# Two layers' norms applied as factors after raw tokens are turned, in a fused two-layer transformer kernel

## The chip, the cores and the metric

The kernel runs on one core of a Trainium2 chip. The metric is the device time of one execution in microseconds, as the median of three runs of the same build. The trace is of one profiled execution; its engines are TensorE (PE, with its weight loads as PEld), VectorE (DVE), ScalarE (ACT), GpSimd (POOL) and SyncE (SP), which issues the transfers.

## What is computed

Two transformer layers on 2 x 512 tokens of width 128, each an attention over a short context (77 rows) and a feed-forward part, each with a layer norm before and a residual after. All is float32. The change touches the second layer alone (`_L1`).

```python
def _layernorm(x, axis=-1, eps=1e-05):
    m = jnp.mean(x, axis=axis, keepdims=True)
    v = jnp.var(x, axis=axis, keepdims=True)
    return (x - m) / jnp.sqrt(v + eps)
...
    def _L1_xattn_ref(x, mem_seq, mem_mask, rms_scale, q_w, kv_w, out_w):
        xn = _rmsnorm(x, rms_scale)
        mn = _rmsnorm(mem_seq, rms_scale)
        q = jnp.einsum('BTD,NDH->BTNH', xn, q_w)
        ...
        q = _apply_rope(q, q_pos) * HEAD_DIM ** (-0.5)
        k = _apply_rope(k, k_pos)
        logits = jnp.einsum('BTKGH,BSKH->BKGTS', q, k, preferred_element_type=jnp.float32)
        masked = jnp.where(mem_mask[:, None, None, None, :], logits, MASK_FILL)
        probs = jax.nn.softmax(masked, axis=-1).astype(x.dtype)
        ...
    def _L1_ffn_ref(x, W, Wp, bp, sim, temp, Wd0, Wu0, Wd1, Wu1, Wd2, Wu2, Wd3, Wu3):
        base = jnp.einsum('bcd,od->bco', x, W)
        proj = _l2norm(xf @ Wp.T + bp, axis=1)
        logits = proj @ _l2norm(sim, axis=0) * jnp.exp(jnp.minimum(temp, CLAMP_MAX))
        lw = jax.nn.softmax(logits, axis=1)
        ret = jnp.where(jnp.arange(E)[None, :] == jnp.argmax(lw, axis=1)[:, None], lw, 0.0)
        l = jnp.stack([(x @ d.T) @ u.T for d, u in zip(downs, ups)])   # ranks 1, 2, 4, 8
        return base + jnp.sum(ret[..., None] * l)
    x = x + _L0_xattn_ref(_layernorm(x), ctx, ctx, ...)
    x = x + _L0_ffn_ref(_layernorm(x), ...)          # 8 experts, two chosen per token
    x = x + _L1_xattn_ref(_layernorm(x), ctx, mask, ...)
    x = x + _L1_ffn_ref(_layernorm(x), ...)
```

## The kernel before

The tokens stay on the chip in `X`, eight tiles of 128 tokens on the partitions. They are worked in four quarters of two tiles (`NQ`, `TQ`). Every engine has its own list of instructions, written out in order, and semaphores alone join the lists; no scheduler moves anything.

Up to about 50 us the first attention runs. Then comes the main loop of PE over 64 units (`up(u)`, `down(u)`; L1282). A quarter has 16 units, numbered m for the block of 16 and k within it: eight experts, each of two units. A unit's up product goes to one of two banks, ACT applies Silu (`hidden`, L393), and four units later the down product of it runs. DVE adds an expert's result, times its gate, to `X` (`gated`, L731). Block m works the experts of quarter m. In its gaps the blocks carry the second layer of earlier quarters, fixed by the value of k: the attention of quarter m-1 (`transposes(2, ...)`, `q1_proj`, `nat1` for the scores, `turn`, `values1`, `out1_proj`) and the last feed-forward part of quarter m-2 (`transposes(3, ...)`, `projections`, `gated_down_rows`, `last_product`). What does not fit runs in a tail behind the loop (L1330 on): the attention of quarter 3 and the last parts of quarters 2 and 3. In the tail PE also runs products that nobody reads, `keep_clock`.

A layer norm goes over four engines. DVE takes mean and variance (`moments`, L490), POOL takes the root by a power (`inverse_root`, L232), DVE subtracts the mean and multiplies by the root into `Z` (`scaled`, L503), and PE turns `Z` so that features lie on the partitions (`transposes`, L935); ACT copies the turned tokens to `ZT`.

The attention's softmax is by DVE's `subtract_max` (L754) and one Exp on ACT for both tiles (`exp1`, L413). In the main loop ACT has Silu loaded, so an Exp between two Silus loads its table and then Silu's again; blocks 1 and 2 do so, and the third Exp stands behind the last Silu (L466).

The last part: `project` (L779) adds the bias to the 32 projected columns, takes the squared length and copies the 32 low-rank columns; `match` (L790) multiplies by the four directions `simn`; `margins` and `choose_one` (L797, L804) scale by the length's root, find the largest, and put the softmax weight into the low-rank columns; these are turned (`gated_down_rows`), copied by ACT to `gdT`, and `last_product` (L1261) adds base and low-rank products in one group of PSUM, which `finish` adds to `X`. Quarter by quarter SP stores `X`.

## Time and profile before

| | us |
|---|---|
| median of three runs | 214.52 |
| lowest, highest | 214.48, 215.18 |
| the profiled execution | 214.23 |
| its span, first to last instruction | 211.7 |
| PE, DVE, ACT, POOL busy | 198.8, 133.2, 88.3, 52.8 |

The span is what the trace covers; the rest of the execution lies around it. A busy share is a mean over stages that differ: in the main loop PE never rests, in the tail the engines wait for one another. Matmuls are pipelined, so two of them overlap in the rows and their sum is more than the time that they take. The chain of waits is followed back from the last instruction, at each step to what released it.

### The profile page before, as it was taken

The page shows a single profiled execution, that of the slowest core. Times are in us where ns is not written, and L with a number is a line of the kernel's source. Part 1 is how long each engine was busy: PE and PEld are TensorE (multiplying, and loading weights), DVE is VectorE, ACT ScalarE, POOL GpSimd, SP SyncE. Part 2 cuts the span into 40 slices and gives each one's busy share as a digit, 9 for nine tenths or more (in the row PEclk, how much of TensorE's full clock was granted, in tenths as well). Part 3 has the DMA queues.
Part 4 walks back from the last instruction along what each step waited for, and adds up shares of the span by engine and source line. Part 5 has one row for each costly group of instructions (what it writes and reads, how often), then busy time and mean ns, then how long its engine had stood idle before and what let it go on. Part 6 is the DMA issues. An engine that isn't in the chain of part 4 may idle for free.

```text
span 211.7 us, 3859 instructions
## 1 busy us (share of the span) xinstructions
PE 198.8 (94%) x1463; PEld 164.7 (78%) x1463; DVE 133.2 (63%) x422; ACT 88.3 (42%) x149; POOL 52.8 (25%) x59
## 2 busy tenths in 40 slices
PE   7989999969999999999989999998999998998993
PEld 5736553334799999999988999987899997775661
DVE  2798768397997879556611826731563681585883
ACT  2275666674333433523384243384233337014010
POOL 4245995007952008400000111020020130111110
PEclk9999999999999999999999999999999999999999
DMA  5996033000000000000000000000000000000001
GB/s 163 390 380 288 2 95 106 0 0 3 0 0 5 0 0 6 0 3 0 0 3 0 3 0 0 3 2 0 28 0 2 3 0 0 28 0 0 2 0 50
DMA packets 4988, 8.27 MB, mean 39 GB/s; under 512 B 413, under 2 KB 3178, under 8 KB 4714
## 3 DMA queue, kind: packets, MB, share of 16 engines
q1 hardware_dynamic: 4394, 7.33, 9.9%
q10 hardware_dynamic: 576, 0.71, 1.2%
q8 instruction: 11, 0.18, 0.4%
q14 instruction: 7, 0.06, 0.1%
HBM read 7.51 MB, written 0.52 MB: 38 GB/s over the span
## 4 chain that ended last, share of the span: by engine, by line
PE 60%; DVE 7%; ACT 5%; issue 3%; POOL 1%; ACTq 0%; POOLq 0%; DVEq 0%
PE PS L1193 24%; PE PS L1178 7%; PE PS L1179 7%; PE PS L1182 7%; DVE PTs L768 2%; ACT L415 2%; PE PS L1233 1%; PE PS L949 1%; PE PS L1225 1%; PE PS L1204 1%; PE PS L1272 1%; ACT Pn L415 1%; DVE Z L505 1%; PE PS L1267 1%; PE PS L1041 1%
## 5 line engine op out<-in xcount | busy, mean ns | idle before, releaser
L398 ACT ACTIVATE H<-PS 128x512 f32<-128x512 f32 x64 | 38.0, 597 | 72.3 <-PE PS L1182 72.0
L1193 PE MATMUL PS<-W2s,H 128*128 128x128 f32 x512 | 68.0, 276 | 0.0
L1193 PEld LDWEIGHTS PS<-W2s,H 128*128 128x128 f32 x512 | 62.6, 192 | 1.2 <-ACT H L398 0.8
L1178 PE MATMUL PS<-Zhi,W1hi 128*128 128x256 f32 x128 | 41.1, 321 | 1.0 <-ACT H L398 1.0
L1182 PE MATMUL PS<-Zlo,W1hi 128*128 128x256 f32 x128 | 36.0, 282 | 0.0
L1179 PE MATMUL PS<-Zhi,W1lo 128*128 128x256 f32 x128 | 36.0, 281 | 0.0
L235 POOL TENSOR_TENSOR rstd<-ve,mhalf 128x2 f32<-128x2 f32 x12 | 8.4, 698 | 96.9 <-DVE ve L501 96.9
L739 DVE SCALAR_TENSOR_TENSOR X<-PS,gate,X 128x128 f32<-128x128 f32 x64 | 19.3, 343 | 14.6 <-PE PS L1193 14.5
L1178 PEld LDWEIGHTS PS<-Zhi,W1hi 128*128 128x128 f32 x128 | 24.4, 190 | 2.2 <-issue 2.2
L1179 PEld LDWEIGHTS PS<-Zhi,W1lo 128*128 128x128 f32 x128 | 24.3, 190 | 0.0
L1182 PEld LDWEIGHTS PS<-Zlo,W1hi 128*128 128x128 f32 x128 | 24.1, 188 | 0.0
L505 DVE TENSOR_SCALAR Z<-X,mv,rstd 128x128 f32<-128x128 f32 x32 | 11.6, 412 | 5.7 <-POOL rstd L235 4.5
L359 ACT ACTIVATE PTs<-PS 103x1024 f32<-103x1024 f32 x12 | 11.8, 1023 | 5.7 <-PE PS L1029 5.7
L1272 PE MATMUL PS<-W1hi,identr 128*128 128x512 f32 x52 | 14.2, 407 | 0.0
L956 PE MATMUL PS<-warm 128*128 128x512 f32 x29 | 10.5, 506 | 1.5 <-DVE warm L657 1.5
L1272 PEld LDWEIGHTS PS<-W1hi,identr 128*128 128x128 f32 x52 | 9.1, 188 | 2.4 <-DVE X L739 0.4
L244 POOL TENSOR_TENSOR W1lo<-Wst,W1hi 128x512 fp32r<-128x512 f32 x8 | 10.7, 1340 | 0.6
L768 DVE RECIPROCAL PTs<-PS 128x256 f32<-128x256 f32 x4 | 7.0, 1756 | 5.5 <-PE PS L1233 5.5
L332 ACT ACTIVATE Qaug<-PS 96x512 fp32r<-96x512 f32 (+1 forms) x12 | 7.1, 591 | 6.5 <-PE PS L964 4.6
L493 DVE BATCH_NORM_STATS2 stats<-X 128x6 f32<-128x128 f32 x32 | 7.5, 282 | 3.2 <-DMA X<-x 3.0
L747 DVE TENSOR_TENSOR Qr<-PS,C1s 128x512 f32<-128x512 f32 x4 | 2.8, 692 | 10.5 <-PE PS L1204 10.5
L332 ACT ACTIVATE ZT<-PS 128x256 f32<-128x256 f32 (+1 forms) x14 | 5.8, 413 | 8.4 <-PE PS L949 7.9
(168 smaller groups left out, 300.7 us busy)
## 6 DMA issues: line engine op xcount, KB each, us to landing
Wst<-up SPq DMA_DIRECT2D x8, 256.0 KB, 5.9
W2s<-down SPq DMA_DIRECT2D x2, 1024.0 KB, 11.5
C1s<-c SPq DMA_DIRECT2D x1, 749.0 KB, 7.7
W1s<-w SPq DMA_DIRECT2D x1, 581.0 KB, 9.0
X<-x SPq DMA_DIRECT2D x2, 256.0 KB, 4.9
out<-X SPq DMA_DIRECT2D x4, 128.0 KB, 1.8
C0s<-c ACTq DMA_DIRECT2D x1, 356.0 KB, 6.7
ctx<-ctx SPq DMA_DIRECT2D x1, 308.0 KB, 6.7
```

What stands on the lines that cost most here:

```text
L244: nc.gpsimd.tensor_tensor(W1lo[:, e, :], Wst[:, k, :], W1hi[:, e, :].bitcast(fp32), ALU.subtract).then_inc(w_up, 1)
L332: return nc.scalar.activation(to, source, ACT.Copy)
L359: nc.scalar.activation(PT[:, u, :, :], PS[0:BK, bank:bank + 2, :], ACT.Exp, scale=float(HD0) ** -0.5).then_inc(exp_ok, 1)
L398: nc.scalar.activation(H[:, u % NH, :], PS[:, u % 2, :], ACT.Silu).then_inc(silu_ok, 1)
L505: last = nc.vector.tensor_scalar(Z[:, t, :], X[:, t, :], mv[:, t, 0:1], rstd[:, t:t + 1], ALU.subtract, ALU.mult)
L739: last = nc.vector.scalar_tensor_tensor(X[:, t, :], PS[:, 2 + n % NY, k * P:(k + 1) * P], gate[:, t, e:e + 1], X[:, t, :], ALU.mult, ALU.add)
L768: link(nc.vector.reciprocal(rs1, PS[:, PV1[q], SQ:2 * SQ]))
L1178: nc.tensor.matmul(to, hi, Zhi[:, columns_of(q)], start=(i == 0), stop=False)
L1179: nc.tensor.matmul(to, lo, Zhi[:, columns_of(q)], start=False, stop=False)
L1182: last = nc.tensor.matmul(to, hi, Zlo[:, columns_of(q)], start=False, stop=(i == 1))
L1193: last = nc.tensor.matmul(PS[:, 2 + n % NY, t * P:(t + 1) * P], H[:, u % NH, i * SQ + t * P:i * SQ + (t + 1) * P], W2s[:, e, 2 * pair + i, :],
L1272: nc.tensor.matmul(PS[:, bank, :], identr[:, :], W1hi[:, 0, :], start=True, stop=True)
```

## The change

In the second layer both norms are taken apart. PE turns `X` as it is, for the attention and for the last part. The mean is taken out of the weights instead: in the first block PE multiplies the weights of query, rotated query, projection, low-rank and base by a matrix of 1/128 (`weight_means`), and DVE subtracts the result from them once (`centre_weights`). The root enters later: as the scale of the Exp (with the factor of the head's width drawn into it), in `lengths`, in the logits, in the residual of the base, and in the weight of the low-rank part.

Four columns more are projected, `W1["pd"]` being 68 wide: they are the projection times the directions, made in `directions`, so `match` goes. The low-rank columns are masked by the choice alone; the softmax weight times the root is applied when their product is added to `X`. Base and low-rank products lie in two places of PSUM, and each is added on its own (`base_residual`, `finish`).

The orders of PE, ACT and DVE are written anew. In the blocks most steps on PE come one or two units earlier, the low-rank rows two, and `out1_proj` and the Exp of block 3 move from the tail or the next block into their own. The tail has 30 unread products where it had 52.

```diff
+            nc.gpsimd.memset(mean[:, :], 1.0 / D)
...

             def exp1(q, t, n):
-                act.wait_ge(sub1_ok, TQ * q + t + n)
-                nc.scalar.activation(Pn1[:, t:t + n, :], Pn1[:, t:t + n, :], ACT.Exp, scale=float(HD1) ** -0.5).then_inc(exp1_ok, n)
+                act.wait_ge(rstd_ok[q], 2)
+                for k in range(t, t + n):
+                    act.wait_ge(sub1_ok, TQ * q + k + 1)
+                    nc.scalar.activation(Pn1[:, k, :], Pn1[:, k, :], ACT.Exp, scale=rstd[:, q * TQ + k:q * TQ + k + 1]).then_inc(exp1_ok, 1)

...

                 e1, e2 = 1e-5, 1e-6
-                a, c = (1.0 + e2, e1 * e2) if layer == 2 else (1.0, e1)
+                a, c = (HD1 * (1.0 + e2), HD1 * e1 * e2) if layer == 2 else (1.0, e1)
                 nc.vector.tensor_scalar(ve[:, span], mv[:, span, 1], a, c, ALU.mult, ALU.add).then_inc(done, 1)
...
                 add_to_x(q, OUT0[q], (q == 1) * SQ)

+
+            def centre_weights():
+                dve.wait_ge(wm_ps, 1)
+                for n, cols in enumerate((slice(W1["q"].start, W1["qrot"].stop), slice(W1["pd"].start, W1["base"].stop))):
+                    width = cols.stop - cols.start
+                    last = nc.vector.tensor_tensor(W1s[:, cols], W1s[:, cols], PS[:, 5, n * 2 * D:n * 2 * D + width], ALU.subtract)
+                last.then_inc(wm_ok, 1)

             def context_norms():
...
                 link(nc.vector.tensor_scalar(sims[:, :], sims[:, :], tscale[:, :], None, ALU.mult))
                 link(nc.vector.tensor_tensor(simn[:, :, :], W1s[:, W1["sim"]].rearrange("p (e n) -> p e n", e=E1),
                                              sims[:, :].unsqueeze(2).broadcast_to([P, E1, PROJ]), ALU.mult))
+                start = W1["pd"].start
+                link(nc.vector.tensor_tensor(simq[:, :, :], W1s[:, start:start + PROJ].unsqueeze(1).broadcast_to([P, E1, PROJ]), simn[:, :, :], ALU.mult))
+                link(nc.vector.reduce_sum(W1s[:, W1["pd"].stop - E1:W1["pd"].stop], simq[:, :, :], AX.X))
+                link(nc.vector.tensor_tensor(simq[:, :, :], W1s[:, W1["bp"]].unsqueeze(1).broadcast_to([P, E1, PROJ]), simn[:, :, :], ALU.mult))
+                nc.vector.reduce_sum(offset[:, :], simq[:, :, :], AX.X).then_inc(g_ok, 1)

             nc.vector.memset(warm[:, :].bitcast(fp32), 0.0).then_inc(warm_ok, 1)
...

-            def project(q):
+            def projected(q):
+                return PS[:, PD[q], SQ:SQ + TQ * (PROJ + RSUM + E1)].rearrange("p (t c) -> p t c", t=TQ)
+
+            def lengths(q):

                 dve.wait_ge(pd_ps, q + 1)
                 ts = quarter(q)
-                got = PS[:, PD[q], SQ:SQ + TQ * (PROJ + RSUM)].rearrange("p (t c) -> p t c", t=TQ)
-                link(nc.vector.tensor_tensor(pj[:, ts, :], got[:, :, 0:PROJ], W1s[:, W1["bp"]].unsqueeze(1).broadcast_to([P, TQ, PROJ]), ALU.add))
-                link(nc.vector.tensor_tensor(sq[:, :, 0, :], pj[:, ts, :], pj[:, ts, :], ALU.mult))
-                link(nc.vector.reduce_sum(ss[:, ts], sq[:, :, 0, :], AX.X))
+                dve.wait_ge(rstd_ok[q], 3)
+                for k in range(TQ):
+                    t = q * TQ + k
+                    last = nc.vector.scalar_tensor_tensor(pj[:, t, :], projected(q)[:, k, 0:PROJ], rstd[:, t:t + 1], W1s[:, W1["bp"]], ALU.mult, ALU.add)
+                link(last)
+                link(nc.vector.tensor_tensor(sq[:, :, :], pj[:, ts, :], pj[:, ts, :], ALU.mult))
+                link(nc.vector.reduce_sum(ss[:, ts], sq[:, :, :], AX.X))
                 nc.vector.tensor_scalar_max(ss[:, ts], ss[:, ts], 1e-24).then_inc(pss_ok, 1)
-                nc.vector.tensor_copy(dn[:, ts, :], got[:, :, PROJ:PROJ + RSUM])
-
-            def match(q):
+
+            def choose_one(q):

                 ts = quarter(q)
-                link(nc.vector.tensor_tensor(sq[:, :, :, :], pj[:, ts, :].unsqueeze(2).broadcast_to([P, TQ, E1, PROJ]),
-                                             simn[:, :, :].unsqueeze(1).broadcast_to([P, TQ, E1, PROJ]), ALU.mult))
-                link(nc.vector.reduce_sum(lg[:, ts, :], sq[:, :, :, :], AX.X))
-
-            def margins(q):
-                ts = quarter(q)
-                dve.wait_ge(prn_ok, q + 1)
-                link(nc.vector.tensor_tensor(lg[:, ts, :], lg[:, ts, :], bc4(rn[:, ts]), ALU.mult))
+                dve.wait_ge(g_ok, 1)
+                for k in range(TQ):
+                    t = q * TQ + k
+                    last = nc.vector.scalar_tensor_tensor(lg[:, t, :], projected(q)[:, k, PROJ + RSUM:], rstd[:, t:t + 1], offset[:, :], ALU.mult, ALU.add)
+                link(last)
                 link(nc.vector.reduce_max(mx[:, ts], lg[:, ts, :], AX.X))
-                nc.vector.tensor_tensor(ex[:, ts, :], lg[:, ts, :], bc4(mx[:, ts]), ALU.subtract).then_inc(d_ok, 1)
-
-            def choose_one(q):
-
-                ts = quarter(q)
+                nc.vector.tensor_tensor(ex[:, ts, :], lg[:, ts, :], bc4(mx[:, ts]), ALU.subtract)
                 link(nc.vector.tensor_tensor(eq[:, ts, :], lg[:, ts, :], bc4(mx[:, ts]), ALU.is_equal))
                 link(nc.vector.tensor_tensor(eq[:, ts, :], eq[:, ts, :], C1s[:, C1["tie4"]].unsqueeze(1).broadcast_to([P, TQ, E1]), ALU.mult))
                 link(nc.vector.reduce_max(mx[:, ts], eq[:, ts, :], AX.X))
                 link(nc.vector.tensor_tensor(eq[:, ts, :], eq[:, ts, :], bc4(mx[:, ts]), ALU.is_equal))
-
+                nc.vector.tensor_tensor(dn[:, ts, :].rearrange("p t (e r) -> p t e r", e=E1),
+                                        projected(q)[:, :, PROJ:PROJ + RSUM].rearrange("p t (e r) -> p t e r", e=E1),
+                                        eq[:, ts, :].unsqueeze(3).broadcast_to([P, TQ, E1, RMAX]), ALU.mult).then_inc(gd_ok, 1)
+
+            def margins(q):
+                ts = quarter(q)
+                dve.wait_ge(gd_ok, q + 1)
+                dve.wait_ge(prn_ok, q + 1)
+                nc.vector.tensor_tensor(ex[:, ts, :], ex[:, ts, :], bc4(rn[:, ts]), ALU.mult).then_inc(d_ok, 1)
+
+            def weights_one(q):
+                ts = quarter(q)
                 dve.wait_ge(ex_ok, q + 1)
                 link(nc.vector.reduce_sum(lw[:, ts], ex[:, ts, :], AX.X))
                 link(nc.vector.reciprocal(lw[:, ts], lw[:, ts]))
-                link(nc.vector.tensor_tensor(eq[:, ts, :], eq[:, ts, :], bc4(lw[:, ts]), ALU.mult))
-                parts = dn[:, ts, :].rearrange("p t (e r) -> p t e r", e=E1)
-                nc.vector.tensor_tensor(parts, parts, eq[:, ts, :].unsqueeze(3).broadcast_to([P, TQ, E1, RMAX]), ALU.mult).then_inc(gd_ok, 1)
+                link(nc.vector.tensor_tensor(lw[:, ts], lw[:, ts], rstd[:, ts], ALU.mult))
+
+            def base_residual(q):
+                dve.wait_ge(base_ps, q + 1)
+                if q < NQ - 1:
+                    dve.wait_ge(f_ps, q + 1)
+                at = SQ * (q < NQ - 1)
+                for k in range(TQ):
+                    t = q * TQ + k
+                    last = nc.vector.scalar_tensor_tensor(X[:, t, :], PS[:, LAST[q], at + k * P:at + (k + 1) * P], rstd[:, t:t + 1], X[:, t, :],
+                                                          ALU.mult, ALU.add)
+                link(last)

             def finish(q):
                 dve.wait_ge(f_ps, q + 1)
-                add_to_x(q, LAST[q], 0)
+                for k in range(TQ):
+                    t = q * TQ + k
+                    last = nc.vector.scalar_tensor_tensor(X[:, t, :], PS[:, UP[q], k * P:(k + 1) * P], lw[:, t:t + 1], X[:, t, :],
+                                                          ALU.mult, ALU.add)
+                last.then_inc(x_ok[q], 1)

             norm_apply(1, 1)
...
-                pe.wait_ge(z_ok[q], layer)
+                if layer == 1:
+                    pe.wait_ge(z_ok[q], 1)
+                elif layer == 2:
+                    pe.wait_ge(y_used, E * (q + 1))
+                else:
+                    pe.wait_ge(x_ok[q], 2)
                 bank = (TURN1, TURN2, TURN3)[layer - 1][q]
-                    last = nc.tensor.transpose(PS[:, bank, t * P:(t + 1) * P], Z[:, q * TQ + t, :], ident)
+                    last = nc.tensor.transpose(PS[:, bank, t * P:(t + 1) * P], (Z if layer == 1 else X)[:, q * TQ + t, :], ident)
                 last.then_inc(zt_ps[q], 1)

...
+
+            def weight_means():
+                pe.wait_ge(w1s_ok, 1)
+                pe.wait_ge(consts, 1)
+                pe.wait_ge(kv1_read, 1)
+                for n, cols in enumerate((slice(W1["q"].start, W1["qrot"].stop), slice(W1["pd"].start, W1["base"].stop))):
+                    width = cols.stop - cols.start
+                    last = nc.tensor.matmul(PS[:, 5, n * 2 * D:n * 2 * D + width], mean[:, :], W1s[:, cols], start=True, stop=True)
+                last.then_inc(wm_ps, 1)
...
             def base_product(q):

+                at = SQ * (q < NQ - 1)
                 for t in range(TQ):
-                    nc.tensor.matmul(PS[:, LAST[q], t * P:(t + 1) * P], ZT[:, q * SQ + t * P:q * SQ + (t + 1) * P], W1s[:, W1["base"]], start=(t == 0), stop=False)
+                    last = nc.tensor.matmul(PS[:, LAST[q], at + t * P:at + (t + 1) * P], ZT[:, q * SQ + t * P:q * SQ + (t + 1) * P], W1s[:, W1["base"]], start=True, stop=True)
+                last.then_inc(base_ps, 1)

...
                 for t in range(TQ):
-                    last = nc.tensor.matmul(PS[:, LAST[q], t * P:(t + 1) * P], gdT[:, t * P:(t + 1) * P], W1s[0:RSUM, W1["up"]], start=False, stop=(t == TQ - 1))
+                    last = nc.tensor.matmul(PS[:, UP[q], t * P:(t + 1) * P], gdT[:, t * P:(t + 1) * P], W1s[0:RSUM, W1["up"]], start=True, stop=True)
                 last.then_inc(f_ps, 1)
...
             for u in range(UNITS):
...
+                    if k == 14:
+                        weight_means()
...
-                    if k == 12 and m < 3 or k == 13 and m == 3:
+                    if k == 11:
                         turn(m - 1, 0)
                         turn(m - 1, 1)
-                    if k == 14 and m < 3:
+                    if k == 13:
                         values1(m - 1)
+                    if k == 15:
+                        out1_proj(m - 1)
...
```

On PE at the end of the main loop, from the last down products to the turn of quarter 3's tokens; L1193 and L1243 are down products, L1233 and L1283 the values, L1272 and L1325 unread products, L1240 and L1290 the output product, L949 and L990 the turn. Before:

```order
L1193 MATMUL PS<-W2s,H 128x128 x8
L1233 MATMUL PS<-PTs,V 32x256 x4
L1233 MATMUL PS<-PTs,ones 32x256 x4
L1272 MATMUL PS<-W1hi,identr 128x512 x8
L949 MATMUL PS<-C0s,Z 128x128 x2
```

Now:

```order
L1283 MATMUL PS<-PTs,V 32x256 x4
L1283 MATMUL PS<-PTs,ones 32x256 x4
L1243 MATMUL PS<-W2s,H 128x128 x8
L1290 MATMUL PS<-W1s,PTs 128x128 x2
L990 MATMUL PS<-C0s,X 128x128 x2
```

The values of quarter 2 stand ahead of the last down products instead of behind them, its output product follows, and the turn reads `X`.

On ACT in the last block, from the Silus (`H`) before the third Exp to the first copy of quarter 3; `Pn` is the scores, `PTs<-PS 32x256` the copy of the low-rank rows, `PTs<-PS 77x4x128` the turned scores. Before:

```order
L398 ACTIVATE H<-PS 128x512 x6
L415 ACT_TABLE_LOAD
L415 ACTIVATE Pn<-Pn 128x616
L332 ACTIVATE PTs<-PS 32x256
L332 ACTIVATE PTs<-PS 77x4x128 x2
L332 ACTIVATE ZT<-PS 128x256
```

Now:

```order
L400 ACTIVATE H<-PS 128x512 x4
L419 ACT_TABLE_LOAD
L419 ACTIVATE Pn<-Pn,rstd 128x308 x2
L400 ACT_TABLE_LOAD
L400 ACTIVATE H<-PS 128x512
L334 ACTIVATE PTs<-PS 32x256
L400 ACTIVATE H<-PS 128x512 x2
L334 ACTIVATE PTs<-PS 77x4x128 x2
L470 ACT_TABLE_LOAD
L334 ACTIVATE ZT<-PS 128x256
```

The Exp, now two, stands three Silus earlier with a load on either side, and a load without a reader near it follows the turned scores.

On DVE in the tail, from the projection of quarter 2 to the residual of quarter 3's attention (`X<-PS,X 128x256`); `pj`, `ss` and `lg` are projected columns, squared lengths and logits, `eq` the choice, `dn` the low-rank columns, the two `PTs` rows `normalise1(3)`. Before:

```order
L784 TENSOR_TENSOR pj<-PS,W1s 128x64
L785 TENSOR_TENSOR sq<-pj 128x2x32
L786 TENSOR_REDUCE ss<-sq 128x2
L787 TENSOR_SCALAR ss<-ss 128x2
L788 COPY dn<-PS 128x64
L768 RECIPROCAL PTs<-PS 128x256
L769 TENSOR_TENSOR PTs<-PS,PTs 128x256
L793 TENSOR_TENSOR sq<-pj,simn 128x256
L795 TENSOR_REDUCE lg<-sq 128x8
L530 TENSOR_TENSOR X<-PS,X 128x256
```

Now, from behind the lengths:

```order
L814 SCALAR_TENSOR_TENSOR lg<-PS,rstd,offset 128x4 x2
L816 TENSOR_REDUCE mx<-lg 128x2
L817 TENSOR_TENSOR ex<-lg,mx 128x8
L818 TENSOR_TENSOR eq<-lg,mx 128x8
L819 TENSOR_TENSOR eq<-eq,C1s 128x8
L820 TENSOR_REDUCE mx<-eq 128x2
L821 TENSOR_TENSOR eq<-eq,mx 128x8
L822 TENSOR_TENSOR dn<-PS,eq 128x64
L781 RECIPROCAL PTs<-PS 128x256
L782 TENSOR_TENSOR PTs<-PS,PTs 128x256
L830 TENSOR_TENSOR ex<-ex,rn 128x8
L530 TENSOR_TENSOR X<-PS,X 128x256
```

The whole choice stands ahead of `normalise1(3)`, and of what stood between that and the residual one small product is left.

## Rows read from the trace of the kernel before

**Rows 1.** The page, engines' busy time and the granted clock by slices.
```profile
PE 198.8 (94%) x1463; PEld 164.7 (78%) x1463; DVE 133.2 (63%) x422; ACT 88.3 (42%) x149; POOL 52.8 (25%) x59
...
PEclk9999999999999999999999999999999999999999
```
**Rows 2.** Chain of waits (start, us, what) from the last gated add.
```profile
181.61 0.62 DVE X L739 x2
182.25 0.50 DVE stats L493 x2
...
183.37 0.71 POOL rstd L235
```
**Rows 3.** Chain of waits, PE's links: projection, two units, low-rank product, values.
```profile
95.13 0.87 PE PS L1204 x4
...
97.61 0.89 PE PS L1193 x8
99.21 0.89 PE PS L1193 x8
...
178.95 0.64 PE PS L1267 x4
...
194.38 1.11 PE PS L1233 x16
```
**Rows 4.** Timeline of PE, its waits in the loop (last column: idle before, releaser).
```profile
109.87 0.36 PE L1178 MATMUL PS<-Zhi,W1hi 128*128 128x256 f32 x1 [0.61 <-ACT H L398]
...
141.79 0.35 PE L1178 MATMUL PS<-Zhi,W1hi 128*128 128x256 f32 x1 [0.39 <-ACT H L398]
...
146.16 0.71 PE L1259 MATMUL PS<-W1s,ZT 128*128 128x128 f32 x4 [0.94 <-ACT PTs L332]
...
177.40 1.10 PE L1225 MATMUL PS<-C0s,Pn 128*77 128x128 f32 x8 [0.71 <-ACT Pn L415]
```
**Rows 5.** Timeline of ACT around the first Exp in the loop.
```profile
105.80 1.28 ACT L415 ACT_TABLE_LOAD   x1
107.10 0.72 ACT L415 ACTIVATE Pn<-Pn 128x616 f32<-128x616 f32 x1
107.83 1.28 ACT L398 ACT_TABLE_LOAD   x1
```
**Rows 6.** Timeline of the tail, all engines, the milestones.
```profile
184.76 0.44 PE L949 MATMUL PS<-C0s,Z 128*128 128x128 f32 x2
...
188.47 0.42 DVE L752 TENSOR_TENSOR Zlo<-Qr,Zhi 128x256 fp32r<-128x256 f32 x1
...
190.04 0.48 DVE L760 TENSOR_REDUCE mx<-PS 128x4 f32<-128x308 f32 x1 [0.26 <-PE PS L1219]
...
191.97 0.46 ACT L415 ACTIVATE Pn<-Pn 128x308 f32<-128x308 f32 x1 [0.44 <-DVE Pn L761]
...
195.51 1.76 DVE L768 RECIPROCAL PTs<-PS 128x256 f32<-128x256 f32 x1 [0.34 <-PE PS L1233]
...
198.60 0.42 DVE L530 TENSOR_TENSOR X<-PS,X 128x256 f32<-128x256 f32 x1
...
201.57 0.44 PE L949 MATMUL PS<-C0s,Z 128*128 128x128 f32 x2 [0.76 <-DVE Z L505]
...
203.18 0.23 DVE L784 TENSOR_TENSOR pj<-PS,W1s 128x64 f32<-128x64 f32 x1
...
205.44 0.16 DVE L801 TENSOR_REDUCE mx<-lg 128x2 f32<-128x8 f32 x1
...
207.11 0.22 DVE L817 TENSOR_TENSOR dn<-dn,eq 128x64 f32<-128x64 f32 x1
...
208.99 0.42 DVE L530 TENSOR_TENSOR X<-PS,X 128x256 f32<-128x256 f32 x1 [1.32 <-PE PS L1267]
```
**Rows 7.** Stretches: PE, PEld, DVE, ACT, POOL busy, granted clock, DMA share, GB/s.
```profile
44.00:48.00 4.00, 2.96 (x24) 1.30 (x23) 3.69 (x9) 2.63 (x3) 0.03 (x1) 1.00 0.00 0
...
211.00:212.00 1.00, 0.00 (x0) 0.00 (x0) 0.00 (x0) 0.00 (x0) 0.00 (x0) 0.50 0.00 0
```

146 lines of the change are left out of this document (71 added, 75 removed).

## The prediction, made before the changed kernel ran

> **What bounds the kernel now.** I began with the page's busy shares and slices [rows 1]: TensorE (PE) is busy 94% of 211.7 us, at full clock throughout, while VectorE (DVE) has 63% and ScalarE (ACT) 42%. Then the chain of waits. It has two kinds of stretch. In the loop over 64 units the chain is PE's own work: a down product of 0.89 us and an up product, 1.60 from one unit's start to the next [rows 3]. There a DVE instruction costs nothing, a PE instruction costs its full length, and ACT costs only where PE stops for it. PE's own rows with a wait show four such stops in the loop [rows 4]: 0.61 and 0.39 us for Silu after an Exp, 0.94 us for the turned low-rank rows, 0.71 us for the third Exp. The second stretch starts with the last gated add at 181.61 [rows 2] and ends with the last residual add at 208.99 [rows 6]. Here the chain hops from engine to engine, so each link counts, wherever it runs. The profiled execution took 214.23 us, 2.53 more than its span, and lies 0.29 under the median 214.52. I sum against 214.23 and add 0.29 at the end.
>
> **The loop.** Four terms, all on PE's path.
>
> Centring the weights adds two products of 256 and 196 columns. The projection of the same kind, two of 256 columns, holds PE 0.87 us [rows 3], so 0.87 x 452/512 = **+0.77**. The means wait for the context keys to be read; DVE has done that two units earlier, so I add nothing (at worst a tenth). DVE's two subtractions, and the three products and sums more in `directions`, lie in its idle time; the first user, the router, comes three units later.
>
> The Exp of a quarter becomes two instructions of 308 columns with the root as scale, for one of 616. One of 308 takes 0.46 [rows 6], one of 616 took 0.72 [rows 5], so each Silu stop grows by 0.2, and the first by 0.1 more, since the router's Tanh now stands in the same gap: +0.5. In the last block the Exp moves from behind the last Silu to between two of them, which makes a third stop like the two in rows 4: (0.61 + 0.39)/2 + 0.2 = 0.7. Together **+1.2**; bounds are 0.4 (only a stop of 0.39 is added, the rest is hidden) and 1.8 (three stops 0.4 longer than before).
> Rows show a table load of 1.28 us, and the next activation 0.02 after it [rows 5]. The Trainium skill, "ScalarE: Activation LUTs", section "What ACT_TABLE_LOAD costs", adds about 93 ns for a scale read from memory: an estimate by that page is 0.56 more for six Exps. No run here shows such an Exp yet.
>
> The low-rank rows are copied on ACT right behind the first Silu after the Exp, before PE wants them, where they had waited until the next block: the stop goes, **-0.94** [rows 4]. In the last quarter's block the like copy comes in time too.
>
> At the loop's end the third Exp's stop behind the last Silu goes, -0.8 (0.71 on PE, somewhat more on its loads). But `values1(2)`, 1.11 us [rows 3], and `normalise1(2)`, 2.22 from reciprocal to product (the like one ran from 195.51 [rows 6] to 197.73), now stand ahead of the last gated add, with two down products (1.78) and 0.2 of waiting beside them: 1.11 + 0.1 + 2.22 - 1.98 = 1.4 later. Balance **+0.6**, less 0.2 for the turn of the low-rank rows, which moves a few units up and is paid there: 0.2 + 0.4 in all, **+0.4** beyond the loop's terms. Loop and its end: 0.77 + 1.2 - 0.94 + 0.4 = **+1.4**.
>
> **The norm ahead of the last query projection.** Before, the last gated add ends at 182.23, statistics, the root on GpSimd (POOL) and the scaling follow, and PE turns the tokens at 184.76 [rows 2, 6]. Now PE turns X itself when the add is done, 0.06 later: **-2.5**. Statistics and root still run, but beside the turn, the copy and the projection, and their first reader is the Exp 5 us on.
>
> **The tail from that turn to the end.** I count from the turn (184.76 = 0) and give each milestone before and after.
> The rotation starts at 2.08 in both. Behind it DVE now does the statistics of quarter 2 (0.98, from 182.25 to the root's start less a hop) before `q1_low`: its end 4.13 becomes 4.7. The first row maximum starts at 5.28 before [rows 6]; PE then still had fillers to finish, which are gone, so 5.55. From its start to the second Exp rows 6 show 1.93 us, so DVE is through with both tiles at 7.45.
> `lengths(2)`: two fused ops on 32 columns (0.30 the pair, from the 0.22 of the bias add on 64 columns [rows 6]; upper bound the gated pair's 0.62 [rows 2]), then three ops in 0.72: 8.5. `choose_one(2)`: a fused pair on 4 columns, 0.27 (same upper bound), six small ops at the pitch of rows 6, nine in the 1.67 us from 205.44 to 207.11, and the masked copy, 0.22: 10.1.
> The second Exp ends at 7.95, the turned copies (0.55 for each tile, behind the turns) at 9.2, the values at 10.35, so `normalise1(3)` runs 10.35 to 12.6 (10.75 to 12.97 before); the output product takes about 0.7, as a group of rows 3 does, and the residual 0.42: 13.8 (14.26). The scaled norm is not needed for the turn, but PE has the output product, `last_product(2)` (two groups of 0.64 [rows 3]) and two fillers (0.5) queued ahead, 2.2 from 12.6 on: the last turn starts at 14.8 where it was 16.81. So of the third norm's 2.5 us only part is gained; PE's queue is late next.
> The projections are ready at 16.4 (1.61 behind the turn, as in rows 6), but DVE is late next again: behind the statistics (end 14.8) stand `weights_one(2)` 0.6 and two fused residual adds of 0.62 with a hop, so `lengths(3)` starts at 16.7 (18.42 before). `lengths` and `choose_one` take 2.6 with hops: the masked rows are out at 19.35 (22.57 before: `match`, the root of the lengths and the softmax stood ahead of them). From there to the low-rank product's end rows 6 show 1.66, from 207.33 to 208.99; with the small Exp now ahead of the copy on ACT, 1.8: 21.15. The base add, the weight and the length's root run beside this. The last add is a fused pair, 0.62, where it was one of 0.42: end at 21.76 instead of 24.65. The store behind it is the same. Tail: **-2.9**. Bounds: if each small fused pair costs the gated pair's 0.62 rather than about 0.3, quarter 2 gives back 0.4 and quarter 3 0.7, so -1.8; if PE reaches the last turn without queueing and DVE is free, -3.8.
>
> **Sum.** 1.4 - 2.5 - 2.9 = -4.0: 214.23 becomes 210.2, and with 0.29 for the median **210.5 us**. With the good bounds of the Exps and the tail, 0.8 and 0.9, it is 208.8; with the poor ones, 0.6 and 1.1, 212.2.
>
> **Rivals.** First, a stop inside the loop that I hold hidden. `choose_one` now stands between the row maxima and the next gated add, and PE wants its rows 6.0 us after the score product begins (three units of 1.60 [rows 3] and the product's own 1.1); DVE has them after 4.3 (0.75 to the first maximum, 1.9 for both tiles, 1.6 for the choice, as in the tail). `normalise1` must be done 3.2 us after the values, and takes 2.3 with its wait. If POOL's work beside it slows DVE by a third, PE stops about 0.75 us in each of two blocks: +1.5, 212.0. Against it: slack of 1.7 and 0.9, and an idle DVE ahead of each.
>
> Second, the table switch costs more than its load. If ACT had to empty itself for 1.38 us at each switch, the new stop would hold two more of these, and 1.38 x 2 = 2.8 would come on top: 213.3. Rows 5 speak against it: 105.80 + 1.28 = 107.08, and the Exp begins at 107.10. That is the cost "ScalarE: Activation LUTs" of the Trainium skill gives in the same section (load and drain, with the rule to batch by set, which this change goes against); the trace shows the load alone.
>
> Third, slower than before: PE's clock falls in the tail. 52 filler products become 30, and PE now has gaps of 1.3 us before the last score product and 1.4 before the last turn of rows. At 1.2 GHz PE's links of the tail take twice as long: values 1.11, `last_product(2)` 1.28 and the last low-rank product 0.64 make 3.0 [rows 3], and the score products, turns, output and projection groups, by the same row, about as much again: +6, 216.5. It decides if the clock falls ahead of the last values; later it costs under 2 us and the kernel stays faster. For it: after 2 us without work, at 211, the granted clock is half [rows 7]. Against it: the same group has four microseconds with PE busy for 2.96 of them, at full clock throughout. The Trainium skill, "TensorE: Matmul & The Clock Gate", section "What's actually happening", has the array fall to half rate after idling; the trace agrees at 211, and shows no fall in shorter gaps.
>
> That turning raw tokens saves nothing because something else ends last is the milder form of the tail's poor bound: even then the -2.5 ahead of the tail stands, as the chain there runs through the norm alone.
>
> **Chances.** The forecast 0.80, the loop stop 0.11, the switch 0.04, the clock 0.05. The first three are faster, save some 0.03 of the second where the stop is worse than I price it. A measurement here tells about 0.3% (0.6 us) from no change: faster 0.92, same 0.03, slower 0.05. The range runs from the good bounds, 208.8, to a little beyond the poor ones, 212.7; that leaves out the switch, the clock, and the worst of the loop stop.
>
> **What would show it.** In the trace of the changed kernel: three PE stops of 0.6 to 0.9 on the first up product after an Exp, and none on the base product; two products of 0.77 in all in the first block; the turn of X right behind the last gated add; `lengths(3)` released by DVE's own queue, not by PE; the last turn behind fillers. Wrong would be a PE stop on the low-rank rows or on `out1_proj` inside the loop, a granted clock under 1.00 before the last add, or a span above 209.9.

## The result, and the profile of the changed kernel

The changed kernel takes **209.47 us** (median of 6 runs, 209.05 to 210.3) against 214.62 for the kernel before in the same session (6 runs, 214.24 to 215.3): a ratio of 0.9769, 95% interval 0.9746 to 0.9792. The forecast was 210.5 with a range of 208.8 to 212.7. The profiled execution of the changed kernel took 209.84 us with a span of 208.1.

First its page: the busy row (us, share of the span, instructions) and the granted clock in 40 slices, to be held against [rows 1].

```profile
PE 194.4 (93%) x1445; PEld 161.9 (78%) x1445; DVE 132.2 (64%) x424; ACT 91.7 (44%) x154; POOL 52.2 (25%) x60
...
PEclk9999999999999999999999999999999999999997
```

The shares are within two points of those of before, so they don't tell where five microseconds went. The timeline does (start, length, engine, line, operation; in brackets the idle time ahead and who ended it). Here is the loop: its first up product, and the three places at which TensorE stops (the last with the down products ahead of it), to be held against [rows 4].

```profile
52.14 0.39 PE L1228 MATMUL PS<-Zhi,W1hi 128*128 128x256 f32 x1
...
109.88 0.39 PE L1228 MATMUL PS<-Zhi,W1hi 128*128 128x256 f32 x1 [0.89 <-ACT H L400]
...
142.03 0.39 PE L1228 MATMUL PS<-Zhi,W1hi 128*128 128x256 f32 x1 [0.58 <-ACT H L400]
...
173.81 1.05 PE L1243 MATMUL PS<-W2s,H 128*128 128x128 f32 x8
175.44 0.39 PE L1228 MATMUL PS<-Zhi,W1hi 128*128 128x256 f32 x1 [0.58 <-ACT H L400]
```

Three stops, all on the up product behind an Exp, none on the base product, as the forecast had it. ScalarE at the third, the one that is new (to be held against [rows 5]):

```profile
170.57 0.60 ACT L400 ACTIVATE H<-PS 128x512 f32<-128x512 f32 x1 [1.00 <-PE PS L1232]
171.19 1.28 ACT L419 ACT_TABLE_LOAD   x1
172.48 1.00 ACT L419 ACTIVATE Pn<-Pn,rstd 128x308 f32<-128x308 f32 x2
173.50 1.28 ACT L400 ACT_TABLE_LOAD   x1
174.79 0.60 ACT L400 ACTIVATE H<-PS 128x512 f32<-128x512 f32 x1
```

And the tail, from the last gated add on, with the milestones of [rows 2, 6]:

```profile
183.56 0.60 DVE L752 SCALAR_TENSOR_TENSOR X<-PS,gate,X 128x128 f32<-128x128 f32 x2
183.70 0.71 PE L1290 MATMUL PS<-W1s,PTs 128*128 128x128 f32 x4 [0.36 <-DVE PTs L782]
184.31 0.41 PE L990 MATMUL PS<-C0s,X 128*128 128x128 f32 x2
...
186.36 0.69 DVE L760 TENSOR_TENSOR Qr<-PS,C1s 128x512 f32<-128x512 f32 x1 [0.87 <-PE PS L1254]
...
189.64 0.48 DVE L773 TENSOR_REDUCE mx<-PS 128x4 f32<-128x308 f32 x1 [0.92 <-PE PS L1269]
191.56 0.55 ACT L419 ACTIVATE Pn<-Pn,rstd 128x308 f32<-128x308 f32 x1 [0.28 <-DVE Pn L774]
194.65 1.76 DVE L781 RECIPROCAL PTs<-PS 128x256 f32<-128x256 f32 x1 [0.51 <-PE PS L1283]
197.67 0.42 DVE L530 TENSOR_TENSOR X<-PS,X 128x256 f32<-128x256 f32 x1 [0.73 <-PE PS L1290]
199.22 0.38 PE L990 MATMUL PS<-C0s,X 128*128 128x128 f32 x2
...
200.77 0.41 DVE L802 SCALAR_TENSOR_TENSOR pj<-PS,rstd,W1s 128x32 f32<-128x32 f32 x2
203.25 0.23 DVE L822 TENSOR_TENSOR dn<-PS,eq 128x64 f32<-128x64 f32 x1
204.39 0.71 PE L1320 MATMUL PS<-W1s,PTs 32*128 32x128 f32 x4 [0.46 <-ACT PTs L334]
205.20 0.61 DVE L854 SCALAR_TENSOR_TENSOR X<-PS,lw,X 128x128 f32<-128x128 f32 x2 [0.41 <-PE PS L1320]
```

The turn of X (184.31) starts 0.15 us behind the end of the gated add (184.16), where it took 2.54 before. The last turn (199.22) waits for nobody that the profile names: TensorE's own queue is in front of it. `lengths(3)` (200.77) has no wait either: VectorE's own queue is in front of it, but the projections that it reads end only 0.04 us before it starts (200.07 + 0.66), so the two are level there. The last add ends at 205.81.

For two traces to be compared they need a common zero. The first up product starts at 51.58 us of the span before and at 52.14 after. The change puts little ahead of it (one small memset, four more columns of weights to load), and it moves as much without any change: unaltered, the changed kernel gave 52.86 in another session, and the kernel before with one late edit 52.63 (below). So I count from that product, in four numbers from the same rows of each timeline: to the end of the last gated add (loop), from there to the turn of the last quarter ahead of its query projection (norm), from the turn to the end of the last add (tail), and their sum, called the stretch.

| kernel | first up product | loop | norm | tail | stretch |
|---|---|---|---|---|---|
| before | 51.58 | 130.64 | 2.54 | 24.65 | 157.83 |
| after | 52.14 | 132.02 | 0.15 | 21.50 | 153.67 |
| after less before | | +1.38 | -2.39 | -3.15 | **-4.16** |
| forecast | | +1.4 | -2.5 | -2.9 | **-4.0** |

The stretch explains 4.16 of the 5.15 us between the medians. The rest is outside it: the time less the span was 2.53 in the profiled execution of before, and 1.74 to 1.83 in all six runs of after. That part is taken up under the last experiment.

### The profile page after: what moved, and what is told of

It reads as the page before. It is cut to its first block, busy times and chain, and to the rows that moved or that the text cites. A ratio compares the mean times of both kernels' runs of the same rounds, so it can differ in the third digit from the quotient of the medians.

```text
span 208.1 us, 3848 instructions
## 1 busy us (share of the span) xinstructions
PE 194.4 (93%) x1445; PEld 161.9 (78%) x1445; DVE 132.2 (64%) x424; ACT 91.7 (44%) x154; POOL 52.2 (25%) x60
## 4 chain that ended last, share of the span: by engine, by line
PE 61%; DVE 7%; ACT 4%; issue 3%; DVEq 0%; ACTq 0%
PE PS L1243 24%; PE PS L1228 7%; PE PS L1229 7%; PE PS L1232 7%; PE PS L1283 2%; PE PS L1254 2%; DVE PTs L781 2%; PE PS L1275 2%; ACT L419 1%; PE PS L990 1%; PE PS L1290 1%; ACT Pn L419 1%; PE PS L1320 1%; PE PS L1082 1%; ACT H L400 1%
## 5 line engine op out<-in xcount | busy, mean ns | idle before, releaser
L1243 PE MATMUL PS<-W2s,H 128*128 128x128 f32 x512 | 68.1, 277 | 0.0
L1243 PEld LDWEIGHTS PS<-W2s,H 128*128 128x128 f32 x512 | 62.6, 191 | 1.7 <-ACT H L400 0.8
L752 DVE SCALAR_TENSOR_TENSOR X<-PS,gate,X 128x128 f32<-128x128 f32 x64 | 19.4, 344 | 14.0 <-PE PS L1243 13.8
L997 PE MATMUL PS<-warm 128*128 128x512 f32 x29 | 11.2, 532 | 1.5 <-DVE warm L670 1.5
L505 DVE TENSOR_SCALAR Z<-X,mv,rstd 128x128 f32<-128x128 f32 x16 | 7.8, 546 | 3.0 <-POOL rstd L236 1.8
L997 PEld LDWEIGHTS PS<-warm 128*128 128x128 f32 x29 | 7.0, 256 | 3.3 <-DVE warm L670 1.4
L568 DVE TENSOR_REDUCE negm<-PS 128x4 f32<-128x308 f32 x16 | 6.9, 472 | 3.6 <-PE PS L1033 3.1
```

The costliest lines, as they stand in the source:

```text
L752: last = nc.vector.scalar_tensor_tensor(X[:, t, :], PS[:, 2 + n % NY, k * P:(k + 1) * P], gate[:, t, e:e + 1], X[:, t, :], ALU.mult, ALU.add)
L997: nc.tensor.matmul(PS[:, bank, :], warm[:, 0:P], warm[:, :], start=True, stop=True)
L1243: last = nc.tensor.matmul(PS[:, 2 + n % NY, t * P:(t + 1) * P], H[:, u % NH, i * SQ + t * P:i * SQ + (t + 1) * P], W2s[:, e, 2 * pair + i, :],
```

## The experiments

Most are the changed kernel with one edit. e0_again is the changed kernel unaltered, e7 reorders two queues, e9 builds on e4, e10 on e7 and e11 on e10; the diffs of these three show what is new against the run that they build on. The last row, e3, is the kernel before with one edit. Each stretch is read from one trace. The table has the same four numbers from each profiled execution, the medians, and the ratio to the kernel before in the same session.

| run | first up product | loop | norm | tail | stretch | median, us | ratio (95%) |
|---|---|---|---|---|---|---|---|
| e1_no_centre | 51.53 | 131.26 | 0.15 | 21.51 | 152.92 | 208.96 | 0.9733 (0.9697 to 0.9768) |
| e2_third_silu | 51.74 | 131.18 | 0.15 | 21.53 | 152.86 | 208.63 | 0.9720 (0.9681 to 0.9760) |
| e4_scaled_attention | 52.17 | 132.01 | 2.62 | 22.50 | 157.13 | 213.15 | 0.9922 (0.9896 to 0.9949) |
| e9_scaled_filled | 52.08 | 132.03 | 2.63 | 21.52 | 156.18 | 212.14 | 0.9885 (0.9844 to 0.9926) |
| e5_scaled_last | 52.19 | 132.02 | 0.15 | 22.99 | 155.16 | 211.37 | 0.9848 (0.9814 to 0.9882) |
| e6_turn_first | 52.27 | 132.04 | 0.14 | 21.97 | 154.15 | 210.43 | 0.9808 (0.9771 to 0.9845) |
| e7_two_queues | 52.84 | 132.02 | 0.15 | 21.20 | 153.37 | 210.02 | 0.9796 (0.9762 to 0.9831) |
| e8_no_fill | 51.54 | 132.04 | 0.15 | 25.21 | 157.40 | 212.81 | 0.9910 (0.9875 to 0.9946) |
| e0_again | 52.86 | 132.04 | 0.14 | 21.53 | 153.71 | 210.20 | 0.9820 (0.9802 to 0.9838) |
| e10_three_queues | 52.04 | 132.04 | 0.14 | 21.03 | 153.21 | 209.43 | 0.9783 (0.9755 to 0.9810) |
| e11_no_root | 51.53 | 132.02 | 0.15 | 20.57 | 152.74 | 208.92 | 0.9757 (0.9721 to 0.9792) |
| e3_before_copy | 52.63 | 129.70 | 2.54 | 24.65 | 156.89 | 214.27 | 1.0003 (0.9986 to 1.0020) |

Read down a column: what an edit does not touch repeats within 0.03 us, while the first column wanders over 1.3 us. A few tenths are read here from the stretch, not from the median.

### What centring costs: e1_no_centre

```diff
-                    if k == 14:
-                        weight_means()
...
-            centre_weights()
```

> The changed kernel without the sums and the subtraction that centre the second layer's weights (that part of the computation is left out; the consumers wait for the loaded weights instead). Theory: the 13 products of weight_means stand in TensorE's queue in the loop, where the trace of the changed kernel shows the up products from unit 19 on 0.77 us later against the kernel before than those ahead of it, and nothing later gives that back: the time falls by 0.77 us, from 209.47 to 208.7. Rival: the loop is held at its end by the gated rows on ScalarE and VectorE, so that what TensorE saves is waited for at its next stop: under 0.3 us.

The stretch falls by 0.75 us and all of it lies in the loop (132.02 to 131.26). The two products (four rows of TensorE in the trace, not the 13 of the expectation) are worth what was forecast, 0.77, and nothing behind them gives it back.

### The third Exp in the loop: e2_third_silu

```diff
-  nc.scalar.activation(Pn1[:, k, :], Pn1[:, k, :], ACT.Exp, scale=...)
+  nc.scalar.activation(Pn1[:, k, :], Pn1[:, k, :], ACT.Silu if q == 2 else ACT.Exp, scale=...)
```

> The changed kernel, whose third pair of Exp inside the loop (quarter 2's) is replaced by Silu, so that ScalarE's function table isn't changed for it and back (that quarter's attention weights are wrong by it; nothing else is changed). Theory: the third stop of TensorE, 0.58 us of gap on the up product at 175.44 and up products 0.84 us later behind it, is owed to the two table loads of 1.28 us on ScalarE beside it: the gap goes and the time falls by 0.84 us to 208.6. Rival: the two activations with a factor for each row (0.55 us each against 0.46) and the wait for their scores are what holds ScalarE, or the end of the loop waits for VectorE's normalise1(2) all the same: the time falls by under 0.3 us.

The loop is 0.84 us shorter, the median 0.84 under that of after. What TensorE waited for (engine and what it reads, releaser, total, times, longest), after and then this run:

```profile
PE PS L1228 <- ACT H L400: 2.1, 3, 0.9
```

```profile
PE PS L1228 <- ACT H L400: 1.5, 2, 0.9
```

One stop of three is gone, 0.6 us of idle time. It costs 0.84 and not 0.58, because the idle column counts from the end of the row before, while without a stop the next product starts ahead of that end. In this run the up product starts 0.25 us before its down products end:

```profile
173.42 1.06 PE L1243 MATMUL PS<-W2s,H 128*128 128x128 f32 x8
174.23 0.36 PE L1228 MATMUL PS<-Zhi,W1hi 128*128 128x256 f32 x1
```

In the changed kernel it starts 0.58 behind that end (173.81 + 1.05, 175.44): 0.58 and 0.25 make 0.83. On ScalarE the two activations still take as long as before, without the loads around them:

```profile
170.18 0.60 ACT L400 ACTIVATE H<-PS 128x512 f32<-128x512 f32 x1 [1.01 <-PE PS L1232]
170.68 0.99 ACT L419 ACTIVATE Pn<-Pn,rstd 128x308 f32<-128x308 f32 x2
171.79 0.60 ACT L400 ACTIVATE H<-PS 128x512 f32<-128x512 f32 x1
```

So the stop is the two table loads' and not the activations'. ScalarE loses 2.56 us to loads, TensorE 0.84: the rest, 1.7 us, was slack between the Silu and the product that waits for it.

### The norm ahead of the query projection: e4_scaled_attention and e9_scaled_filled

```diff
+            norm_apply(2, 3)
...
-  last = nc.tensor.transpose(..., (Z if layer == 1 else X)[:, q * TQ + t, :], ident)
+  last = nc.tensor.transpose(..., (Z if layer == 1 or (layer, q) == (2, 3) else X)[:, q * TQ + t, :], ident)
```

> The changed kernel, where the last quarter's norm ahead of its query projection is written out again on VectorE and the turn reads the scaled tokens (the root is then applied twice, once there and once by the factors later). Theory: this is the 2.4 us that the change took from between the last gated product and the turn (184.76 less 182.22 before, 184.31 less 184.16 after), all of it on the path: 209.47 + 2.4 = 211.9. Rival: VectorE's or TensorE's queue is late there anyway (the output product of quarter 2 is queued ahead of the turn, and the next quarter's softmax work), so that under 1 us comes back: below 210.5.

The norm's stretch comes back in full, 0.15 to 2.62. But the tail behind it grew by 1.00 as well, which neither theory had. The stretches of the trace (start and end, length, busy time of PE, PEld, DVE, ACT, POOL with the number of instructions, granted clock, DMA) show why:

```profile
184.00:186.00 2.00, 0.43 (x4) 0.24 (x3) 1.08 (x6) 0.00 (x0) 0.67 (x1) 1.00 0.00 0
186.00:188.00 2.00, 1.18 (x5) 0.79 (x6) 0.93 (x3) 0.38 (x1) 0.02 (x1) 0.95 0.00 0
188.00:190.00 2.00, 2.00 (x7) 1.54 (x7) 0.27 (x1) 0.00 (x0) 0.00 (x0) 0.50 0.00 0
190.00:192.00 2.00, 1.59 (x5) 0.92 (x4) 1.90 (x8) 0.69 (x2) 0.09 (x1) 0.70 0.00 0
```

TensorE waited for the norm from 184.4 to 186.8, and then its granted clock fell to 0.50, the level of 1.2 GHz: by these means from about 187.8 to 191.2. The query projection, four products in 1.13 us in the changed kernel, ran in it:

```profile
186.80 0.41 PE L993 MATMUL PS<-C0s,Z 128*128 128x128 f32 x2 [2.38 <-DVE Z L505]
...
187.69 2.01 PE L1257 MATMUL PS<-ZT,W1s 128*128 128x256 f32 x4
```

The kernel before had eight filler products in that wait, which the change had taken out together with the wait. The next run put eight back:

```diff
+            keep_clock(8)
             pe.wait_ge(y_used, NQ * E - 2)
             transposes(2, 3)
```

> The run with the scaled attention once more (the root is applied twice), with eight filler products of 128x512 on TensorE's queue during the wait for the norm, as the kernel before has them there. Theory: of the 3.7 us that the run without them lost, 2.4 us are the norm's own path and the other 1.2 us the clock, which fell to 0.50 behind TensorE's wait of 2.38 us: with the fillers the clock stays at 1.00 and the time is 209.47 + 2.4 = 211.9. Rival: the norm itself costs more than the 2.4 us read from the trace, by VectorE's later work being behind, and the fillers change nothing: 213.1 again.

```profile
184.00:186.00 2.00, 2.00 (x12) 1.52 (x10) 1.02 (x7) 0.00 (x0) 0.70 (x1) 1.00 0.00 0
186.00:188.00 2.00, 1.48 (x7) 0.82 (x7) 0.93 (x3) 0.38 (x1) 0.00 (x0) 1.00 0.00 0
```

Same wait for the norm (2.63), full clock, and the tail is 21.52 again: the clock cost 0.98 and the norm 2.5. The gain at this place stands as forecast, -2.5; and with the wait gone, the granted clock of the changed kernel is 1.00 there without a filler ahead of the turn (the last fence of this document).

### The last norm: e5_scaled_last

```diff
+            norm_apply(3, 3)
...
+  ... (Z if layer == 1 or (layer, q) == (3, 3) else X)[:, q * TQ + t, :] ...
```

> The changed kernel, where the last norm of the last quarter is written out again on VectorE ahead of its turn (the root is then applied twice). Theory: before, 2.55 us lay from the end of the residual to the turn; after, 0.9 us lie there, in which TensorE's queue is late (fillers, the output product and the last product of quarter 2 stand ahead of the turn). So the norm's removal was worth only 2.55 less 0.9: the time rises by 1.65 us to 211.1. Rival: the queue would have been late in the same way behind a norm (its work runs beside it, not before it), and VectorE's finish(2) waits behind the norm as well: it rises by 2.5 us or more, to 212.0.

The tail is 1.49 longer, near the theory's 1.65 and a whole microsecond from the rival's 2.5: of the third norm's removal only a part was gained, as the forecast had said, since other things were queued ahead of that turn. Which ones, the next runs ask.

### Whose queue is late: e6_turn_first, e7_two_queues, e10_three_queues, e11_no_root

The forecast had named TensorE's queue as late ahead of the last turn and VectorE's ahead of `lengths(3)`. First TensorE's alone was freed:

```diff
             out1_proj(3)
+            transposes(3, 3)
             last_product(2)
             keep_clock(2)
-            transposes(3, 3)
```

> The changed kernel, where the last turn stands on TensorE's queue ahead of quarter 2's last product and two fillers instead of behind them; nothing is left out. The prediction named two queues as late one behind the other: TensorE's ahead of the last turn (0.9 us between the end of the residual at 198.09 and the turn at 199.0 in the trace of the changed kernel), and VectorE's ahead of lengths(3), where finish(2), which waits for that last product, ends at 200.85 beside the projections' end at 200.73. Theory: both are late by the same amount, so freeing TensorE alone gives nothing: the time stays within 0.3 us of 209.47. Rival: only TensorE's order holds the last turn, and the whole 0.9 us comes back: 208.6.

```profile
198.30 0.44 PE L990 MATMUL PS<-C0s,X 128*128 128x128 f32 x2 [0.52 <-DVE X L530]
...
199.96 0.61 DVE L846 SCALAR_TENSOR_TENSOR X<-PS,rstd,X 128x128 f32<-128x128 f32 x2 [0.25 <-PE PS L1320]
...
201.38 0.41 DVE L802 SCALAR_TENSOR_TENSOR pj<-PS,rstd,W1s 128x32 f32<-128x32 f32 x2 [0.16 <-PE PS L1298]
```

The turn now stands right behind the residual, 13.85 us after the query turn where it was 14.91. Yet `lengths(3)` starts at 16.93 instead of 16.46: quarter 2's last product and the fillers now come behind the turn, `base_residual(2)` (199.96) waits 0.25 for that product with `finish(2)` behind it, the projections stand behind the fillers, and `lengths(3)` waits 0.16 for them. The rival is out: freeing TensorE alone lost 0.47. That is more than the theory's zero, too: in this order the projections were late.

Then both were freed:

```diff
-            keep_clock(8)
-            out1_proj(3)
             last_product(2)
             keep_clock(2)
+            out1_proj(3)
+            keep_clock(2)
             transposes(3, 3)
...
+            base_residual(2)
             residual1(3)
             norm_stats(3, 3)
             weights_one(2)
-            base_residual(2)
-            finish(2)
             lengths(3)
             choose_one(3)
             margins(3)
             base_residual(3)
+            finish(2)
```

> The changed kernel with both queues freed; nothing is left out. On TensorE quarter 2's last product and two fillers take the place of eight fillers ahead of the output product, so that only two fillers stand between it and the last turn; on VectorE base_residual(2) goes ahead of residual1(3), and finish(2) goes behind base_residual(3). Theory: the last turn moves up to the end of the residual, and nothing waits for VectorE at lengths(3): 0.7 to 0.9 us less than 209.47, that is 208.6 to 208.8. Rival: the six fillers that are left out cost the clock, as the longer wait did in the run with the scaled attention (granted clock 0.50 from 188 to 190 us there): no gain or a loss, 209.5 to 211.

```profile
199.10 0.44 PE L990 MATMUL PS<-C0s,X 128*128 128x128 f32 x2
...
201.03 0.41 DVE L802 SCALAR_TENSOR_TENSOR pj<-PS,rstd,W1s 128x32 f32<-128x32 f32 x2 [0.52 <-POOL rstd L236]
```

Only 0.30 came back, not 0.7 to 0.9. `lengths(3)` starts 16.02 us behind the query turn, 0.44 earlier than in the changed kernel, and the releaser tells what holds it: it now waits 0.52 us for the **root** on GpSimd. The norm was taken off the turn's path, but its factor enters at `lengths(3)`, and statistics and root from the residual's end to there (198.62 + 0.42 to 201.03) take 2.0 us. That was a third thing in line, which the forecast did not name. Two smaller things took their share. The fillers ahead of the output product end the residual 14.03 behind the query turn instead of 13.78. And the last add ends 5.18 behind the start of `lengths(3)` instead of 5.04, since `weights_one(3)` now stands behind `finish(2)`. The clock rival is out as well: the granted clock is 1.00 in that tail up to 206.

The next version freed the residual of two fillers, so that the statistics start earlier, and put `weights_one(3)` ahead of `finish(2)`:

```diff
             last_product(2)
-            keep_clock(2)
             out1_proj(3)
...
             base_residual(3)
-            finish(2)
             weights_one(3)
+            finish(2)
             finish(3)
```

> The order of the run with both queues freed, with three things mended; nothing is left out. The two fillers between quarter 2's last product and the output product are gone, so that the residual of quarter 3 isn't held by them (it ended 14.03 us behind the query turn there, 13.78 in the changed kernel), weights_one(3) stands ahead of finish(2), and with the residual the last norm's statistics come earlier: in that run lengths(3) waited 0.52 us for the root from GpSimd, at 16.02 us behind the turn against 16.46. Theory: the root, that is the norm's own chain (statistics on VectorE, root on GpSimd), is the third thing that is late there, and lengths(3) starts 0.25 us earlier still, at 15.75; the stretch from the first up product to the last addition falls by 0.6 us to 153.05, the time to 208.9. Rival: lengths(3) is held by the projections or by VectorE's queue again, and the stretch stays at 153.4.

```profile
200.06 0.41 DVE L802 SCALAR_TENSOR_TENSOR pj<-PS,rstd,W1s 128x32 f32<-128x32 f32 x2 [0.52 <-POOL rstd L236]
...
204.12 1.13 DVE L854 SCALAR_TENSOR_TENSOR X<-PS,lw,X 128x128 f32<-128x128 f32 x4
```

`lengths(3)` starts 15.84 us behind the query turn (15.75 expected) and waits for the root again. The stretch is 153.21, 0.50 under that of the unaltered kernel in the same session (153.71), of the 0.6 expected. Most of what is missing is that start, 0.09 late; the end still follows 5.19 behind it, for `finish(2)` and the last add now stand in one row of four on VectorE (204.12) and the last add waits for its neighbour. In time it is 209.43 (208.59 to 210.08) against 210.20 (210.10 to 210.60) beside it. Half a microsecond of that is the stretch; the rest is within what the start-up wanders.

Last, the root was taken out of `lengths(3)` and `choose_one(3)`:

```diff
-                dve.wait_ge(rstd_ok[q], 3)
+                if q < 3:
+                    dve.wait_ge(rstd_ok[q], 3)
...
-  ... rstd[:, t:t + 1], W1s[:, W1["bp"]], ALU.mult, ALU.add)
+  ... rstd[:, t:t + 1] if q < 3 else 1.0, W1s[:, W1["bp"]], ALU.mult, ALU.add)
```

> The same order, where lengths(3) and choose_one(3) take the factor 1 in place of quarter 3's root and do not wait for it (so that quarter's routing goes by unscaled projections; base_residual(3) still takes the root). Theory: the root is what lengths(3) waits for, so that without it lengths(3) starts when its projections are there, some 15.4 us behind the query turn against 15.75, and the stretch from the first up product to the last addition is 0.3 us under that of the run with the root: 152.75. Rival: VectorE's queue (statistics and weights_one(2) ahead of lengths(3)) holds it: the same within 0.1.

The stretch falls by 0.47, more than the 0.3 of the theory. `lengths(3)` starts 15.62 behind the query turn instead of 15.84 and waits for its projections, so the root did hold it, by 0.22. The other quarter microsecond was not foreseen. The row of `lengths(3)` and the groups of VectorE by form (count, busy us, mean ns) show it, all in this one run:

```profile
199.32 0.29 DVE L803 SCALAR_TENSOR_TENSOR pj<-PS,W1s 128x32 f32<-128x32 f32 x2 [0.28 <-PE PS L1301]
...
L803 DVE SCALAR_TENSOR_TENSOR pj<-PS,rstd,W1s 128x32 f32<-128x32 f32 x6 | 1.2, 244 | 0.0
L815 DVE SCALAR_TENSOR_TENSOR lg<-PS,rstd,offset 128x4 f32<-128x4 f32 x6 | 1.0, 215 | 0.0
L803 DVE SCALAR_TENSOR_TENSOR pj<-PS,W1s 128x32 f32<-128x32 f32 x2 | 0.3, 186 | 0.3 <-PE PS L1301 0.3
L815 DVE SCALAR_TENSOR_TENSOR lg<-PS,offset 128x4 f32<-128x4 f32 x2 | 0.2, 152 | 0.0
```

With the factor 1 in the instruction in place of a root read from memory each is 0.06 us shorter, four of them 0.24. The same two pairs of quarter 3 take 0.41 and 0.34 us in e10, 0.29 and 0.22 here. 0.22 + 0.24 is the 0.47, within 0.01.

### What the fillers hold: e8_no_fill

The edit takes out all eight `keep_clock` calls of the tail, 30 products.

> The changed kernel without any filler product on TensorE behind the loop; nothing of the result is left out. This asks what the prediction's clock rival (a fall in the tail, 6 us) stood on. Theory: the tail keeps its clock only by the fillers: the run with the scaled attention, in which TensorE waited 2.38 us, showed a granted clock of 0.50 for some 2.7 us behind that wait, and without fillers such stretches stand one behind another: 3 to 6 us more, 212.5 to 215.5, with a granted clock near 0.5 in most of the tail. Rival: the changed tail has so little work of its own on the path that the clock matters little: within 1 us of 209.47.

```profile
186.00:190.00 4.00, 1.81 (x12) 1.81 (x12) 2.93 (x11) 0.69 (x2) 0.74 (x1) 0.95 0.00 0
190.00:194.00 4.00, 2.80 (x18) 1.92 (x21) 3.23 (x17) 2.29 (x4) 0.70 (x1) 0.50 0.01 2
...
206.00:209.00 3.00, 1.76 (x6) 0.98 (x6) 1.70 (x8) 0.58 (x2) 0.00 (x0) 0.50 0.00 0
```

From about 190 on the clock is 0.50 up to the end, and the tail 3.71 us longer. The clock rival of the prediction described a real thing, at the right place (ahead of the last values), but at too high a price: 6 us were forecast for it, and with no filler at all it is 3.7, net of what TensorE's shorter queue gives back. In that state the changed kernel would still have been ahead of the kernel before (0.9910), so this rival would not have come out on the slower side.

### The copy's wait, and the time outside the span: e3_before_copy

```diff
-                if m >= 3 and k == 1:
-                    gated_down_copy(m - 3)
...
+                    if k == 15:
+                        gated_down_copy(m - 2)
...
-            gated_down_copy(1)
```

> The kernel before, with one part of the change alone: the copies of the low-rank rows (gated_down_copy) stand in ScalarE's queue at the end of their own block, as in the changed kernel, and not one block later behind a gated row's activation; nothing is left out. Theory: it takes away the wait of the second layer's base product, whose gap in TensorE was 0.94 us and behind which the up products fell back by 1.17 us in the comparison of the two traces: the stretch from the first up product to the last addition falls from 157.83 by 1.17 to 156.7, and the time from 214.6 to 213.5. By the gap alone it is 0.94. Rival: the copy's wait is filled by another wait at the end of the loop (VectorE's normalise1), under 0.3 us. It also tells whether the 2.0 to 2.8 us of the time that lie outside the span of the kernel before, against 1.75 of all versions of the changed kernel, belong to its program: then they stay with this one.

The loop is 0.94 us shorter than that of before (130.64 to 129.70), the size of the gap [rows 4] and not 1.17. But it gets there in two steps. TensorE's row for that product has no wait any more:

```profile
146.00 0.28 PE L1181 MATMUL PS<-Zlo,W1hi 128*128 128x256 f32 x1
146.12 0.61 PE L1258 MATMUL PS<-W1s,ZT 128*128 128x128 f32 x4
...
177.52 1.10 PE L1224 MATMUL PS<-C0s,Pn 128*77 128x128 f32 x8 [0.96 <-ACT Pn L415]
```

The up products behind it are 1.19 us earlier: the gap, 0.16 of overlap that it broke (146.00 + 0.28 to 146.12) and a slower start of 0.1 behind it; 0.25 of it is given back at the third Exp, whose stop is 0.96 where it was 0.71 [rows 4]. That the sum is the gap is chance.

But the **time** did not move: ratio 1.0003. The spans of its ten runs have a mean of 211.76 us against 212.27 for the 15 of before beside it, half a microsecond less; and what lies outside the span went the other way, 2.34 to 2.93 us (mean 2.59) against 1.78 to 2.44 (mean 2.01). All versions of the changed kernel have 1.73 to 1.83. So the part outside the span can hide an edit of this size. The changed kernel and its versions keep to their range in every session; the kernel before does not: its mean is 2.37 in one session (ten runs), 2.46 in another (13 runs) and 2.01 in this one, so that the 2.59 of e3 can't be put down to its edit. No row of the trace shows what it is, since it lies outside the trace. That stays open, and with it 0.2 to 0.8 us of the 5.15 (2.01 to 2.53 before, less 1.74 to 1.83 after).

> The changed kernel itself, unaltered, beside the versions with other queue orders. It fixes what a difference of a few tenths is worth: in the traces so far the first up product of the loop starts between 51.5 and 52.8 us of the span, whichever kernel ran, while the stretch from there to the last addition repeats within 0.05 us where the code repeats. Theory: the time's spread (209.05 to 210.3) is the start-up's, and the stretch reads 153.67 again, with a median of 209.5 within 0.4. Rival: the stretch itself varies by some tenths.

The unaltered kernel read 153.71, within 0.04 of its first trace, but 210.20 us beside these versions, 0.7 more than in the first session and more than the 0.4 that was allowed for. Its first up product starts at 52.86 in place of 52.14: the start-up is later by the same 0.7. Beside the kernel before it is 0.9820 (0.9802 to 0.9838), 4.04 us, within a tenth of the difference of the stretches. Of the 5.15 in the first session about one microsecond is not in the stretch.

## Why the prediction held, point by point

**Loop, +1.4 forecast, +1.38 in the trace.** The sum met, but not each of its terms. Centring: 0.77 forecast, 0.76 in e1. The Exps: 1.2 forecast (0.3, 0.2 and 0.7), and the same up product before and after is later by 0.30, 0.19 and 0.84 across the three stops; e2 confirms the 0.84. The third was sized as the mean of the two gaps of before plus 0.2; a gap of 0.58 costs 0.84, with the overlap of a quarter microsecond that a stop breaks (e2). Sizing stops by the idle column alone was the slip. The copy was undersized in the same way: -0.94 forecast, -1.17 in the trace of after. The turn of the low-rank rows, moved a few units up, costs 0.21 in the loop; the forecast names this 0.2 and then leaves it out of its sum, which should have read +1.6. The loop's end: +0.4 forecast, +0.24. So 0.77 + 1.33 - 1.17 + 0.21 + 0.24 make the 1.38, and that the forecast's 1.4 is so near is luck: the omitted 0.2 and the Exps' 0.13 on one side, the copy's 0.23 and the end's 0.16 on the other. The last gated add now does stand behind `normalise1(2)`: its row starts at 183.56, the output product that needs the same `normalise1(2)` at 183.70, after 0.36 of waiting for it.

**Norm, -2.5 forecast, -2.39.** The mechanism is shown by e9, which puts 2.5 back. The difference is that output product (183.70), which stands ahead of the turn: 0.15 between add and turn instead of 0.06.

**Tail, -2.9 forecast, -3.15.** Counted from the turn, forecast and measured: rotation 2.08 and 2.05; end of `q1_low` 4.7 and 4.41; first maximum 5.55 and 5.33; `normalise1(3)` 10.35 and 10.34; residual's end 13.8 and 13.78; last turn 14.8 and 14.91; `lengths(3)` 16.7 and 16.46; masked rows out 19.35 and 19.17; end 21.76 and 21.50. The one term with bounds, the small fused pairs, was taken at 0.30 and 0.27 and measured 0.40 and 0.34 (200.77 and the like); they lie near the lower bound, as taken. The link from the first maximum to `normalise1(3)` was 0.2 too short in the forecast and the start 0.2 too late, so they met again by luck. Ahead of the last turn the forecast adds up product, last product and fillers to 2.2, where its own parts (0.7, 1.28, 0.5) make 2.5; the trace has 2.36 from the end of `normalise1(3)`. In all, the tail gains 1.96 up to the start of `lengths(3)`, 1.44 from there to the masked rows, and gives 0.25 back at the end. Of this e5 shows 1.49; that the shorter choice is worth 1.44 is read from the rows and no run isolates it. That PE's queue is late next ahead of the last turn is shown by e6, where the turn came 1.06 earlier. That DVE's queue is late ahead of `lengths(3)` is shown only in part: projections and queue are level there, and no run freed VectorE alone; with both freed (e7) the start came 0.44 earlier. That the root is late right behind these was missed. It changed nothing in the sum, for in the changed kernel the root is there (199.94) 0.8 us before `lengths(3)` starts, but it took part of what e7 was expected to bring; in e10's order it holds 0.22 (e11).

**The median.** The sum of -4.0 met the stretch's -4.16. The step that was off is the last one, which carried over what lies around the stretch. Between the two profiled executions the whole account is 214.23 - 4.16 + 0.56 (later start of the loop) - 0.79 (2.53 outside the span before, 1.74 after) = 209.84, the time that was measured. I had put both at nothing, and they nearly cancel. The larger slip is the +0.29 from the profiled execution to the median, carried over from the kernel before: after the change the median lies 0.37 under the profiled execution instead. That makes 0.66 of the 1.03 us between 210.5 and 209.47. With the start-up of the other session the same kernel gives 210.20, 0.3 from the forecast.

**The rivals.** The stop inside the loop did not come: TensorE waits on three rows there, all for Silu. The table switch costs its load and no more: the Silu ends at 171.17 and the load starts at 171.19; 171.19 + 1.28 is 172.47, and the Exp starts at 172.48. The Trainium skill, "ScalarE: Activation LUTs", section "What ACT_TABLE_LOAD costs", adds a drain of about 1380 ns to each switch; no row here shows it. The Trainium skill's rule to batch by set (same page, section "Table sets: the hidden batching unit") is borne out only by the 0.84 of e2. The Trainium skill's section on the load's cost also gives about 93 ns for each operand of an activation that is read from memory; here the trace agrees: 0.55 us with the root as scale against 0.46 without [rows 6]. The clock held because of the fillers (e8): the granted clock is 1.00 from 183 to 204 us and falls only behind TensorE's last product.

```profile
183.00:204.00 21.00, 17.79 (x108) 12.46 (x106) 16.72 (x69) 4.49 (x12) 3.52 (x5) 1.00 0.03 7
204.00:206.00 2.00, 0.71 (x4) 0.52 (x4) 1.30 (x6) 0.34 (x1) 0.00 (x0) 0.86 0.00 0
```

## What to carry to other kernels

Taking a step off a chain is worth its length only down to the next thing in line: ask at each reader of what you deferred, for here a norm that left the turn came back as a factor two microseconds later, behind two queues that hid it. Sum such a change from one fixed instruction to another in the trace and compare that stretch, since start-up and what lies outside the span moved the time by as much as several of these edits. Size a stop by where the next product would have started, not by the idle column alone. Where a wait goes, its fillers can go with it; where a wait is put back, put them back as well, or the clock adds its own price.

## What the runs showed of the hardware

- The start-up wanders: the first up product lies between 51.53 and 52.86 us across these traces (52.14 and 52.86 for one and the same kernel), while the 150 us behind it repeat within 0.05 where the code is the same.
- A stop of TensorE costs more than its idle column shows: 0.84 us for a gap of 0.58 (e2), 1.19 for one of 0.94 (e3), mostly since without a stop the next product starts before the row ahead of it ends (by 0.25 in e2, by 0.16 in e3).
- A factor that VectorE reads from memory made `scalar_tensor_tensor` 0.06 us longer than a constant (244 against 186 ns, 215 against 152), on ScalarE 0.09 (0.55 against 0.46).
- After a wait of 2.38 us with little else on TensorE the granted clock was 0.50 for a while (e4), and with eight filler products in the same wait it stayed at 1.00 (e9): 0.98 us on the path.
- The time outside the span was 1.73 to 1.83 us in every run of the changed kernel and its versions, and 1.78 to 2.95 in those of the kernel before and of e3. Why is open.
